# The second feed-forward of a macaron transformer block on 512 tokens at once

## The chip, the cores and the metric

The kernel runs on the 8 cores of one Trainium2 chip. Each core takes one sequence of 512 tokens, and the cores exchange nothing. The metric is the device time in microseconds of the slowest core.

## What is computed

For each sequence `x` (512 tokens x 128), a feed-forward, attention with an inner feed-forward, and the first feed-forward again with the same weights. The change touches only the last line:

```python
x = x + 0.5 * ffn(layernorm(x))
x = x + attn(layernorm(x))            # attention, then an inner gated feed-forward
x = x + 0.5 * ffn(layernorm(x))       # "second outer feed-forward"

def ffn(x):                           # weights are -1, 0 or 1; s are scales by output channel
    h = silu((x @ w1.T) * w1_s) * ((x @ w2.T) * w2_s)     # 128 -> 512
    h = gelu((h @ h1.T) * h1_s)                           # 512 -> 512
    h = gelu((h @ h2.T) * h2_s)                           # 512 -> 512
    return (h @ w3.T) * w3_s                              # 512 -> 128
```

## The kernel before

Everything is held transposed: channels on the 128 partitions, tokens along the free axis. The 512 hidden channels are four chunks of 128. The 512 tokens are two halves `j` of `SH` = 256. The same split serves as chunks of outputs (`c`) and chunks of the contraction, called keys (`k`).

**Number format.** A 32-bit activation is written as a high part (`HI`, in the format `F32R`, which TensorE takes in one pass) and a low part (`LO` = value - high). As the weights are exact in the high format, a product is two matmuls: weight x high, weight x low. `pe_gated_by_flag` and `pe_hidden` hold a second copy of these matmuls on the raw weights, behind a branch on a flag that is only taken for weights that are not exact; so each chunk begins with a COMPARE_AND_BRANCH on TensorE's queue.

**Stages of the second outer feed-forward**, `f2` with the layer name `"a"`:

1. `pe_xT` (L245) transposes the normalised tokens of a half into a PSUM bank. ScalarE writes the high part of `xT` (`act_xT`, L252), VectorE the low part (`dve_xT`, L259). For half 0, `act_xT_first` (L270) also writes an unsplit copy, from which `pe_gated_first` (L277) makes the gates of chunk 0.
2. Gates. For chunk `c` of half `j`, TensorE fills bank "a" (w1) and bank "u" (w2), two matmuls of 256 tokens each (L321, L322). ScalarE takes the Silu of "a" into `g` (L329), VectorE multiplies with "u" into `hf` (L351), ScalarE copies the high part into `H` (L335), and the low part is a subtract (L374): on GpSimd for chunks 0 and 1, on VectorE for chunks 2 and 3 (`dve_chunks`).
3. h1 (`pe_hidden`, L407): per half and output chunk, 8 matmuls of 256 tokens (4 keys x high, low) add up in one bank. The first chunk of a half waits for the low parts of that half. ScalarE applies Gelu twice, into the high part (L416) and into `g` (L418), and VectorE makes the low part (L424).
4. h2: the same matmuls on h1's output, then one Gelu into `hy` (L431).
5. `pe_out` (L441): the product with w3 in full 32-bit precision, one bank per half; VectorE adds it to `x` (L449), and SyncE stores the half.

**What sets the order.** Each engine has its own queue of instructions in the order in which the code below `with nc.Block()` lists them; semaphores tie the queues together. `last_uses()` lists the uses of PSUM banks in order. Ahead of each use, TensorE waits until the last reader of that bank is done (`pe_take`). Before the change the uses of this feed-forward go round banks 2 to 6, and `g` and `hf` have four slots of 256 tokens, so a writer waits for the low part of four chunks earlier (`wait_slot`).

TensorE's list for this feed-forward is: transposes of half 0; four matmuls on zeros to keep the clock (`pe_keep_clock`, L716); chunk 0 unsplit; chunk 1; transposes of half 1; chunks 2 and 3 of half 0; chunks 0 to 3 of half 1; h1 for both halves; h2 for both halves; the output product for both halves.

Of the kernel before, what the change touches and what calls it, by code (L numbers as in the profile page):

```python
# [18 lines left out]
F32 = mybir.dt.float32  # L19
# [4 lines left out]
ALU = mybir.AluOpType  # L24
# [3 lines left out]
P = 128  # L28
NCORES, S, D = 8, 512, 128
NT = S // P  # L30
HALVES = 2
# [89 lines left out]
def flat(v):  # L121
    return v.rearrange("p i d -> p (i d)")
# [84 lines left out]
class Ffn:  # L207
# [20 lines left out]
    def lo_of(self, key):  # L228
        return self.dve_lo if self.on_dve(key) else self.pool_lo
# [181 lines left out]
    def act_h1(self, act, j, c, scale):  # L411

        key = ("h1", j, c)
        bank = self.ring.bank(key, SH)
        self.ring.wait_filled(act, key)
        act.activation(self.b.H[:, j, 1, c, HI], bank, ACT.Gelu, scale=scale[:, c:c + 1]).then_inc(self.hi.sem, 1)  # L416
        self.wait_slot(act, key)
        act.activation(self.b.g[:, self.slot(key)], bank, ACT.Gelu,  # L418
                       scale=scale[:, c:c + 1]).then_inc(self.ring.read["act"], 1)
# [29 lines left out]
        self.nc.vector.tensor_tensor(flat(x), flat(x), out, ALU.add).then_inc(self.ring.reader((name, j)), 1)  # L449


def after_h2(j, k):
    return ("h2", j, k)

# [5 lines left out]
def gated_uses(layer, j, chunks, banks):  # L460
    uses = [((layer, kind, j, c), {"a": "act", "u": "dve"}[kind]) for c in chunks for kind in "au"]
    return [(name, reader, next(banks)) for name, reader in uses]


def hidden_uses(layer, j, chunks, banks):
    return [((layer, j, c), "act", next(banks)) for c in chunks]
# [20 lines left out]
def last_uses():  # L487

    ring = cycle([2, 3, 4, 5, 6])
    uses = [(("xT", "ia", 0), "dve", 0)] + gated_uses("ia", 0, range(2), ring)  # L490
    uses += [(("xT", "ia", 1), "dve", 1)] + gated_uses("ia", 0, range(2, KC), ring)
    uses += gated_uses("ia", 1, range(IY_AFTER), ring) + [(("iy", 0), "dve", 7)]
    uses += gated_uses("ia", 1, range(IY_AFTER, KC), ring) + [(("iy", 1), "dve", 1), (("xT", "a", 0), "dve", 0)]
    uses += gated_uses("a", 0, range(2), ring) + [(("xT", "a", 1), "dve", 7)] + gated_uses("a", 0, range(2, KC), ring)
    uses += gated_uses("a", 1, range(KC), ring)
    for layer in ("h1", "h2"):
        for j in range(HALVES):
            uses += hidden_uses(layer, j, range(KC), ring)
    return uses + [(("y", 0), "dve", 7), (("y", 1), "dve", 0)]


def max_units(g):
# [39 lines left out]
def build(nc, x_in, ffn_w12, ffn_h, ffn_w3, ffn_scales, ffn_s3, attn_qkvo, attn_w13, attn_w2, attn_norms,  # L542
          tables, out):
    with ExitStack() as ctx:
        def sem(name):
            return ctx.enter_context(nc.semaphore(name))
# [69 lines left out]

        f1 = Ffn(nc, fb, sem, "f1", A, ["a"], dve_chunks=(3,))
        f2 = Ffn(nc, fb, sem, "f2", C, ["ia", "a"], dve_chunks=(2, 3))
        ln = [Norms(nc, sb, sem, "ln0", exponent, 1.0, EPS),

              Norms(nc, sb, sem, "ln1", exponent, 1.0 + EPS, EPS * EPS),
# [86 lines left out]
        def act_table(act, function):  # L708

            act.activation(warm[:, :], ones[:, :], function)  # L710
# [289 lines left out]
        with nc.Block() as block:  # L1000
# [27 lines left out]
            @block.gpsimd  # L1028
            def _(pool):
                g.memset(exponent[:, :], -0.5)  # L1030
                g.memset(zeros[:, :], 0.0).then_inc(zeros_ready, 1)
                pool.wait_ge(zeros_ready, 1)
                g.affine_select(out=ident[:, :], in_=zeros[:, :], compare_op=ALU.not_equal, fill=1.0, base=0,
                                pattern=[[-1, P]], channel_multiplier=1).then_inc(ident_ready, 1)
                g.memset(q_cols[:, :, :, PADS].bitcast(F32), 0.0)
                g.memset(k_cols[:, :, :, M_COL:M_COL + 2].bitcast(F32), 1.0)
                g.memset(k_cols[:, :, :, M_COL + 2:].bitcast(F32), 0.0)
                g.memset(V[:, :, :, DK:DK + 1], 1.0)
                g.memset(V[:, :, :, DK + 1:], 0.0).then_inc(consts, 1)
                pool.wait_ge(consts, 1)  # L1040
                for j in range(HALVES):
                    ln[0].pool_factor(pool, j)
                weights_hi(pool, "h1a", g.tensor_copy, pool_hi)
                f1.pool_gated(pool, 0, [0])
                weights_hi(pool, "h1b", g.tensor_copy, pool_hi)
                f1.pool_gated(pool, 0, range(1, KC))
                f1.pool_gated(pool, 1)
                pool_constants(pool)
                for j in range(HALVES):
                    ln[1].pool_factor(pool, j)  # L1050

                    cols = slice(NTH * j, NTH * (j + 1))
                    g.tensor_scalar(lnorm_base[:, cols], ln[1].mv[:, cols, 1], 1.0, EPS, ALU.mult,
                                    ALU.add).then_inc(lnorm_step, 1)
                    pool.wait_ge(lnorm_step, j + 1)
                    g.tensor_tensor(lnorm[:, cols], lnorm_base[:, cols], exponent[:, :], ALU.pow).then_inc(lnorm_ready, 1)
                for i in range(NT):
                    pool_qk_lo(pool, i)
                for name in POOL_LO:
                    pool_weights_lo(pool, name)  # L1060
                for c in range(NG):
                    pool_mask(pool, c)
                for j in range(HALVES):
                    ln[2].pool_base(pool, j)
                    ln[2].pool_factor(pool, j)
                for j in range(HALVES):
                    ln[3].pool_factor(pool, j)
                for j in range(HALVES):
                    f2.pool_gated(pool, j)

            @block.scalar
            def _(act):
# [55 lines left out]
                f2.act_gated(act, 0, scales[:, 0], {1: lambda: f2.act_xT(act, "a", 1, None)})  # L1128
                f2.act_gated(act, 1, scales[:, 0], {KC - 1: lambda: act_table(act, ACT.Gelu)})
                for j in range(HALVES):  # L1130
                    for c in range(KC):
                        f2.act_h1(act, j, c, scales[:, 2])
                for j in range(HALVES):
                    for c in range(KC):
                        f2.act_h2(act, j, c, scales[:, 3])

            @block.vector
            def _(dve):
# [87 lines left out]
                f2.dve_gated(dve, 0, 0, scales[:, 1])  # L1226
                f2.dve_gated(dve, 0, 1, scales[:, 1])
                f2.dve_xT(dve, "a", 1, None)
                for j in range(HALVES):
                    for c in range(KC):  # L1230
                        if j > 0 or c > 1:
                            f2.dve_gated(dve, j, c, scales[:, 1])
                    f2.dve_gated_lo(dve, j, 2)
                    f2.dve_gated_lo(dve, j, 3)
                for j in range(HALVES):
                    for c in range(KC):
                        f2.dve_h1(dve, j, c)
                for j in range(HALVES):
                    f2.dve_out(dve, "y", j, xh[j])

            @block.tensor
            def _(pe):
# [114 lines left out]
                f2.pe_gated_first(pe, "a", W12)  # L1357
                f2.pe_gated_by_flag(pe, "a", 0, (w1, w2), (raw_w1, raw_w2), inexact_w, [1])
                f2.pe_xT(pe, "a", 1, ident[:, :])
                f2.pe_gated_by_flag(pe, "a", 0, (w1, w2), (raw_w1, raw_w2), inexact_w, range(2, KC))  # L1360
                f2.pe_gated_by_flag(pe, "a", 1, (w1, w2), (raw_w1, raw_w2), inexact_w)
                for layer, before, w, came, src, inexact_h in (("h1", "a", h1, raw_h1, 0, inexact_h1),
                                                                ("h2", "h1", h2, raw_h2, 1, inexact_h2)):
                    for j in range(HALVES):
                        f2.pe_hidden(pe, layer, j, before, w, came, src, inexact_h)
                for j in range(HALVES):
                    f2.pe_out(pe, "y", j, after_h2, w3s)


# [43 lines left out]
```

## Time and profile before

| what | us |
|---|---|
| median of 3 runs | 149.69 |
| lowest, highest of the 3 | 149.51, 150.01 |
| span of the profiled execution, slowest core | 147.4 |
| median less that span (what lies around it) | 2.3 |
| spans of the 8 cores | 146.0 to 147.4 |
| TensorE busy in the span | 132.0 |
| ScalarE, VectorE, GpSimd busy | 88.6, 82.2, 36.1 |

The span runs from the first to the last instruction on the core. The profiled execution's own device time is not listed apart from its span; the three runs above are unprofiled executions. PE is TensorE's matmul row, PEld its weight loads, which lie beside matmuls. DVE is VectorE, ACT ScalarE, POOL GpSimd. Matmul rows overlap: a row's duration runs from its first column to its last result, so the distance of two starts, not the duration, is what one matmul costs in a run of them. "issue" is time in which the engine waited for nothing that the profile shows.

### The profile page before, as it was taken

How to read it: one execution, taken by the hardware profiler on the slowest of the kernel's cores; microseconds unless marked ns; L12 is line 12 of the kernel's file. 1: busy time of each engine (PE TensorE's matmuls, PEld its weight loads, DVE VectorE, ACT ScalarE, POOL GpSimd, SP SyncE). 2: the span in 40 equal slices, each digit the busy share in tenths (PEclk: the TensorE clock that was granted, in tenths of full speed). 3: DMA queues.
4: the chain of work that ended last, by engine and by line, in shares of the span. 5: the costliest groups of instructions: out<-in, count | busy, mean ns of one | idle time of the engine just before them, and what ended most of it. 6: DMA issues, size and time to landing. Idle time of an engine off the chain costs nothing.

```text
span 147.4 us, 3256 instructions; the slowest of 8 cores (146.0 to 147.4 us)
## 1 busy us (share of the span) xinstructions
PE 132.0 (90%) x920; PEld 98.5 (67%) x920; DVE 82.2 (56%) x207; ACT 88.6 (60%) x196; POOL 36.1 (24%) x66
## 2 busy tenths in 40 slices
PE   4899799999869789999999999797699988999992
PEld 1268598999625465667557555445399755999992
DVE  1638568563577669989848911023564767453011
ACT  4027699642565599488728859673352258997520
POOL 6326530000473900013305114230300123300000
PEclk9999999999999999999999999999999999999999
DMA  3967106311000000000000000000000000000002
GB/s 89 206 210 242 40 7 158 117 46 46 29 0 2 0 4 2 0 0 0 7 0 0 0 4 0 0 4 0 0 2 4 0 0 7 0 4 4 4 0 71
DMA packets 2612, 4.84 MB, mean 33 GB/s; under 512 B 672, under 2 KB 1056, under 8 KB 2592
## 3 DMA queue, kind: packets, MB, share of 16 engines
q1 hardware_dynamic: 2448, 4.56, 10.9%
q8 instruction: 13, 0.21, 0.6%
q14 instruction: 7, 0.06, 0.1%
q10 hardware_dynamic: 144, 0.01, 0.1%
HBM read 4.30 MB, written 0.26 MB: 31 GB/s over the span
## 4 chain that ended last, share of the span: by engine, by line
PE 74%; DVE 8%; issue 7%; ACT 7%; DMA 2%; POOL 0%; DVEq 0%; ACTq 0%; POOLq 0%
PE psum L407 19%; PE psum L874 9%; PE psum L441 8%; PE psum L834 6%; PE psum L908 6%; PE psum L305 5%; PE psum L296 4%; PE psum L807 3%; PE psum L836 2%; ACT wide L819 2%; DMA x<-in_x 2%; PE psum L245 2%; PE psum L321 2%; PE psum L716 2%; PE psum L757 1%
## 5 line engine op out<-in xcount | busy, mean ns | idle before, releaser
L407 PE MATMUL psum<-wide,h 128*128 128x256 f32 x256 | 32.0, 285 | 0.8 <-issue 0.5
L407 PEld LDWEIGHTS psum<-wide,h 128*128 128x128 f32 x256 | 31.0, 191 | 1.6 <-issue 1.6
L843 DVE TENSOR_REDUCE neg_max<-psum 128x1 f32<-128x384 f32 (+3 forms) x44 | 25.7, 637 | 4.8 <-PE psum L836 4.3
L885 ACT ACTIVATE place<-psum 128x512 f32<-128x512 f32 x40 | 22.3, 616 | 9.8 <-PE psum L874 9.5
L896 POOL TENSOR_SCALAR_AFFINE_SELECT place<-place 128x512 f32<-128x512 f32 x16 | 10.0, 635 | 35.6 <-ACT place L885 35.6
L834 PE MATMUL psum<-wide,qT 128*128 128x512 f32 (+1 forms) x44 | 18.0, 427 | 0.7 <-ACT qT L813 0.4
L874 PE MATMUL psum<-qT,wide 128*128 128x384 f32 (+2 forms) x64 | 17.9, 355 | 0.5 <-ACT place L885 0.2
L716 PE MATMUL psum<-zero 128*128 128x512 bf16 x44 | 14.1, 448 | 1.9 <-DVE ones L1141 1.9
L177 POOL TENSOR_TENSOR ln_factor<-ln_base,exponent 128x2 f32<-128x2 f32 x8 | 5.5, 693 | 31.9 <-DVE ln_base L157 31.6
L431 ACT ACTIVATE hy<-psum,scales 128x256 f32<-128x256 f32 x16 | 7.6, 476 | 9.2 <-PE psum L407 8.9
L874 PEld LDWEIGHTS psum<-qT,wide 128*128 128x128 f32 x64 | 10.3, 192 | 3.4 <-issue 3.1
L836 PE MATMUL psum<-mask,ident 128*128 128x128 bf16 (+2 forms) x44 | 11.2, 254 | 0.0
L908 PE MATMUL psum<-place,V 128*16 128x256 f32 (+3 forms) x144 | 9.8, 404 | 1.1 <-ACT ctxs L925 1.1
L329 ACT ACTIVATE g<-psum,scales 128x256 f32<-128x256 f32 x16 | 7.3, 469 | 4.9 <-PE psum L305 3.2
L834 PEld LDWEIGHTS psum<-wide,qT 128*128 128x128 f32 x44 | 8.3, 189 | 2.8 <-issue 2.6
L424 DVE TENSOR_TENSOR wide<-g,wide 128x256 fp32r<-128x256 f32 x16 | 6.7, 424 | 5.9 <-ACT g L418 5.9
L449 DVE TENSOR_TENSOR x<-x,psum 128x256 f32<-128x256 f32 x6 | 2.5, 422 | 13.3 <-PE psum L441 13.3
L819 ACT ACTIVATE wide<-psum,tables 128x512 fp32r<-128x512 f32 x14 | 8.6, 714 | 1.7 <-PE psum L807 1.7
L305 PE MATMUL psum<-place,raw_w 128*128 128x256 f32 x32 | 8.8, 421 | 0.8 <-DVE hf L351 0.8
L374 POOL TENSOR_TENSOR wide<-hf,wide 128x256 fp32r<-128x256 f32 x10 | 7.1, 731 | 9.2 <-ACT wide L335 9.2
L716 PEld LDWEIGHTS psum<-zero 128*128 128x128 bf16 x44 | 4.8, 110 | 6.5 <-issue 4.6
L351 DVE SCALAR_TENSOR_TENSOR hf<-psum,scales,g 128x256 f32<-128x256 f32 x16 | 7.5, 480 | 2.9 <-ACT g L329 2.2
(112 smaller groups left out, 208.4 us busy)
## 6 DMA issues: line engine op xcount, KB each, us to landing
raw_h<-in_ffn_h SPq DMA_DIRECT2D x4, 512.0 KB, 5.3
raw_w<-in_ffn_w SPq DMA_DIRECT2D x2, 256.0 KB, 3.9
place<-in_attn_w SPq DMA_DIRECT2D x2, 256.0 KB, 3.4
x<-in_x SPq DMA_DIRECT2D x1, 256.0 KB, 3.0
w<-in_ffn_w SPq DMA_DIRECT2D x1, 256.0 KB, 2.7
wa<-in_attn_qkvo SPq DMA_DIRECT2D x1, 256.0 KB, 3.2
iw<-in_attn_w SPq DMA_DIRECT2D x1, 256.0 KB, 2.6
out_x<-x SPq DMA_DIRECT2D x2, 128.0 KB, 1.7
```

What stands on the lines that cost most here:

```text
L305: pe.matmul(bank, w[:, c * P:(c + 1) * P], self.b.xTw[:, j], start=True, stop=True).then_inc(self.ring.filled, 1)
L407: last = pe.matmul(bank, w[:, k, cols], self.b.H[:, j, src, k, dp], start=(k == 0 and dp == HI), stop=(k == KC - 1 and dp == LO))
L441: last = pe.matmul(bank[:, i * P:(i + 1) * P], self.b.hy[:, j, k, i * P:(i + 1) * P], w[:, k, :], start=(k == 0 and i == 0), stop=(k == KC ...
L716: pe.matmul(psum[:, bank, :], zeros.to_broadcast([P, P]), zeros.to_broadcast([P, S]), start=True, stop=True)
L819: last = act.activation(kz[:, HG * c + r], M.bank(("kT", c)), ACT.Copy, scale=rows[:, r:r + 1])
L834: pe.matmul(heads, qT[:, c, i * P:(i + 1) * P], kz[:, HG * c + r0:HG * c + r0 + n, 0:width], start=True, stop=False)
L836: pe.matmul(heads[:, :, i * P:width], ident16[:, :], mask16[:, :].unsqueeze(1).to_broadcast([P, n, P]), start=False, stop=True).then_inc(X ...
L843: v.tensor_reduce(neg_max[:, c % 2, i, r0:r0 + n], seen, AX_X, ALU.max, negate=True).then_inc(X.read["dve"], 1)
L874: last = pe.matmul(bank[:, col:col + S - j * P if j != 3 else S], kz[:, HG * c + r, j * P:(j + 1) * P], qT[:, c, j * P:S], start=True, sto ...
L885: act.activation(PT[:, c % 2, u], psum[:, score_bank(n), :], ACT.Exp, scale=SCALE).then_inc(exps, 1)
L896: g.affine_select(out=view, in_=view, compare_op=ALU.is_ge, fill=0.0, base=0, pattern=[[0, HG], [1, P]], channel_multiplier=-1).then_inc(m ...
L908: last = pe.matmul(psum[SLOT * r:SLOT * r + NV, bank, first:past], V[:, j, HG * c + r, :], PT[:, c % 2, u, at + first:at + past], start=(j ...
```

## The change

A new class `WideFfn` does the gates, h1, h2 and the output product of the second outer feed-forward; the first one keeps the old code. The gates are cut into six units of (chunk, tokens): "0f" and "1f" are chunks 0 and 1 for tokens 0 to 255 (front), "0b" and "1b" the same chunks for tokens 256 to 511 (back), "2" and "3" are chunks 2 and 3 for all 512 tokens. h1 has its four output banks open at once and adds keys as they come: key 0 and 1 in front and back parts of 256 tokens, keys 2 and 3 with 512. h2 works on 512 tokens throughout. `g`, `hf` move to the tile `place`, which is free by then and has room for all 512 tokens of 4 chunks, so `wait_slot` is gone. GpSimd makes the low parts of "0f", "1f" and "1b", VectorE those of "0b", "2", "3" and of h1. The transposes and the normalisation ahead of them stay as they are.

```diff
+    UNITS = {"0f": (0, slice(0, SH)), "1f": (1, slice(0, SH)), "0b": (0, slice(SH, S)), "1b": (1, slice(SH, S)),
+             "2": (2, slice(0, S)), "3": (3, slice(0, S))}
...
+    def pe_gate(self, pe, unit, weights, raws, inexact):
...
+            for bank, w in zip(banks, weights):
+                pe.matmul(bank, w[:, chunk], hi, start=True, stop=False)
+                pe.matmul(bank, w[:, chunk], lo, start=False, stop=True).then_inc(self.ring.filled, 1)
...
+    def pe_h1(self, pe, chunks, made, cols, w, raw, inexact, first=False, ends=False):
...
+            for k, units in made.items():
+                for unit in units:
+                    self.lo_of(unit).wait(pe, unit)
+                for c in chunks:
+                    for dp in (HI, LO):
+                        last = pe.matmul(banks[c][:, cols], weights[:, k, c * P:(c + 1) * P], read(self.H[:, 0, k, dp, cols]),
+                                         start=(first and k == min(made) and dp == HI),
+                                         stop=(ends and k == max(made) and dp == LO))
...
@@ last_uses @@
-    uses += gated_uses("a", 0, range(2), ring) + [(("xT", "a", 1), "dve", 7)] + gated_uses("a", 0, range(2, KC), ring)
-    uses += gated_uses("a", 1, range(KC), ring)
-    for layer in ("h1", "h2"):
-        for j in range(HALVES):
-            uses += hidden_uses(layer, j, range(KC), ring)
-    return uses + [(("y", 0), "dve", 7), (("y", 1), "dve", 0)]
+    ring = cycle([2, 3, 4, 5])
+    uses += gate_uses(UNITS_BEFORE_XT, ring) + [(("xT", "a", 1), "dve", 7)] + gate_uses(UNITS_AFTER_XT, ring)
+    uses += [(("h1", c), "act", bank) for c, bank in enumerate((6, 1, 0, 7))]
+    uses += [(("h2", c), "act", next(ring)) for c in range(KC)]
+    return uses + [(("y", 0), "dve", 6), (("y", 1), "dve", 1)]
...
@@ scalar @@
+                for unit in UNITS_BEFORE_XT:
+                    f2w.act_silu(act, unit, scales[:, 0])
+                f2.act_xT(act, "a", 1, None)
+                for unit in UNITS_BEFORE_XT:
+                    f2w.act_gate_hi(act, unit)
+                for units in (("0b", "1b"), ("2", "3")):
+                    for unit in units:
+                        f2w.act_silu(act, unit, scales[:, 0])
+                    for unit in units:
+                        f2w.act_gate_hi(act, unit)
+                act_table(act, ACT.Gelu)
...
@@ vector @@
+                f2w.dve_gate(dve, "0b", scales[:, 1])
+                f2w.dve_gate(dve, "1b", scales[:, 1])
+                f2w.gate_lo(dve, v, "0b")
+                f2w.dve_gate(dve, "2", scales[:, 1])
+                f2w.dve_gate(dve, "3", scales[:, 1])
+                f2w.gate_lo(dve, v, "2")
+                f2w.gate_lo(dve, v, "3")
...
@@ tensor @@
-                f2.pe_gated_by_flag(pe, "a", 0, (w1, w2), (raw_w1, raw_w2), inexact_w, range(2, KC))
-                f2.pe_gated_by_flag(pe, "a", 1, (w1, w2), (raw_w1, raw_w2), inexact_w)
-                for layer, before, w, came, src, inexact_h in (("h1", "a", h1, raw_h1, 0, inexact_h1),
-                                                                ("h2", "h1", h2, raw_h2, 1, inexact_h2)):
-                    for j in range(HALVES):
-                        f2.pe_hidden(pe, layer, j, before, w, came, src, inexact_h)
...
+                C.wait_read(pe, ("xT", "a", 1))
+                f2w.pe_gate(pe, "0b", (w1, w2), W12, inexact_w)
+                f2w.pe_gate(pe, "1b", (w1, w2), W12, inexact_w)
+                f2w.pe_h1(pe, chunks, {0: ["0f"]}, front, h1, raw_h1, inexact_h1, first=True)
+                f2w.pe_h1(pe, chunks, {1: ["1f"]}, front, h1, raw_h1, inexact_h1)
+                f2w.pe_gate(pe, "2", (w1, w2), W12, inexact_w)
+                f2w.pe_gate(pe, "3", (w1, w2), W12, inexact_w)
+                f2w.pe_h1(pe, chunks, {0: ["0b"]}, back, h1, raw_h1, inexact_h1)
+                f2w.pe_h1(pe, chunks, {1: ["1b"]}, back, h1, raw_h1, inexact_h1)
+                f2w.pe_h1(pe, [0, 1], {2: ["2"]}, both, h1, raw_h1, inexact_h1)
+                f2w.pe_h1(pe, [0, 1], {3: ["3"]}, both, h1, raw_h1, inexact_h1, ends=True)
+                for c in (2, 3):
+                    f2w.pe_h1(pe, [c], {2: ["2"], 3: ["3"]}, both, h1, raw_h1, inexact_h1, ends=True)
+                f2w.pe_h2(pe, chunks, [0], h2, raw_h2, inexact_h2, first=True)
+                f2w.pe_h2(pe, chunks, [1], h2, raw_h2, inexact_h2)
+                for c in chunks:
+                    f2w.pe_h2(pe, [c], [2, 3], h2, raw_h2, inexact_h2, ends=True)
```

On TensorE, behind the transposes of half 1, the queue before goes on with the gates of chunk 2 of half 0 (the rows on `raw_w` are the branch not taken; seven such chunks stand in a row, then 16 blocks of h1 and h2):

```order
L245 MATMUL psum<-ident,xn 128x128 x2
L312 COMPARE_AND_BRANCH
...
L318 UNCONDITIONAL_BRANCH
...
L394 COMPARE_AND_BRANCH
L399 MATMUL psum<-wide,raw_h 128x256 x8
L394 UNCONDITIONAL_BRANCH
L407 MATMUL psum<-wide,h 128x256 x8
L402 UNCONDITIONAL_BRANCH
```

The same place on TensorE in the changed kernel, from the gates of "1b" through h1's key 1 (front) to the gates of "2":

```order
L484 MATMUL psum<-xT,w 128x256
L485 MATMUL psum<-xT,w 128x256
L482 UNCONDITIONAL_BRANCH
L537 COMPARE_AND_BRANCH
...
L531 MATMUL psum<-wide,h 128x256 x8
L539 UNCONDITIONAL_BRANCH
L478 COMPARE_AND_BRANCH
...
L484 MATMUL psum<-xT,w 128x512
L485 MATMUL psum<-xT,w 128x512
```

The blocks of eight h1 matmuls on 256 tokens now stand between gates, and chunks 2 and 3 of the gates behind them are 512 wide.

On ScalarE, the queue before, from the second Silu to the table load's `warm` instruction and h1:

```order
L329 ACTIVATE g<-psum,scales 128x256 x2
L252 ACTIVATE xT<-psum 128x256
L335 ACTIVATE wide<-hf 128x256
L329 ACTIVATE g<-psum,scales 128x256
...
L710 ACTIVATE warm<-ones 128x1
L335 ACTIVATE wide<-hf 128x256 x2
L416 ACTIVATE wide<-psum,scales 128x256
L418 ACTIVATE g<-psum,scales 128x256
```

and in the changed kernel:

```order
L497 ACTIVATE place<-psum,scales 128x256 x2
L252 ACTIVATE xT<-psum 128x256
L511 ACTIVATE wide<-place 128x256 x2
...
L497 ACTIVATE place<-psum,scales 128x512 x2
L511 ACTIVATE wide<-place 128x512 x2
L863 ACTIVATE warm<-ones 128x1
L545 ACTIVATE wide<-psum,scales 128x512
L546 ACTIVATE place<-psum,scales 128x512
```

The table load with its `warm` instruction moves behind the last two copies of the high part; Silu and copies come in pairs of units, and from "2" on every pass takes 512 tokens.

## Rows read from the trace of the kernel before

Durations and starts are in microseconds unless marked ns; a window's row gives its length, then busy time and instructions of each engine.

**Rows 1.** The page, parts 1 and 4: busy time, and the chain that ended last by engine.

```profile
PE 132.0 (90%) x920; PEld 98.5 (67%) x920; DVE 82.2 (56%) x207; ACT 88.6 (60%) x196; POOL 36.1 (24%) x66
...
PE 74%; DVE 8%; issue 7%; ACT 7%; DMA 2%; POOL 0%; DVEq 0%; ACTq 0%; POOLq 0%
```

**Rows 2.** Windows, core 7: gates, then h1 and h2.

```profile
core 7: us, PE busy (x) PEld busy (x) DVE busy (x) ACT busy (x) POOL busy (x), PEclk, DMA share, GB/s
117.68:125.63 7.95, 6.28 (x35) 4.62 (x35) 5.47 (x16) 5.39 (x16) 2.66 (x4) 1.00 0.01 3
125.63:141.08 15.45, 15.45 (x129) 15.45 (x130) 4.99 (x12) 11.93 (x28) 0.88 (x2) 1.00 0.01 3
```

**Rows 3.** Timeline, TensorE: start us, us, instructions [idle before <- releaser].

```profile
117.68 1.10 PE L277 MATMUL psum<-place,raw_w 128*128 128x256 f32 x4
119.18 0.36 PE L321 MATMUL psum<-xT,w 128*128 128x256 f32 x1 [0.40 <-issue]
...
119.99 0.41 PE L245 MATMUL psum<-ident,xn 128*128 128x128 f32 x2
120.54 0.36 PE L321 MATMUL psum<-xT,w 128*128 128x256 f32 x1
...
121.92 0.36 PE L321 MATMUL psum<-xT,w 128*128 128x256 f32 x1 [0.16 <-issue]
...
122.47 0.36 PE L321 MATMUL psum<-xT,w 128*128 128x256 f32 x1
...
125.63 15.61 PE L407 MATMUL psum<-wide,h 128*128 128x256 f32 x128 [0.34 <-issue]
141.08 3.74 PE L441 MATMUL psum<-w3s,hy 128*128 128x128 f32 x32
```

**Rows 4.** Groups by shape, 117 us on: busy us, mean ns of one.

```profile
L329 ACT ACTIVATE g<-psum,scales 128x256 f32<-128x256 f32 x8 | 3.6, 467 | 1.6 <-PE psum L322 0.8 <-PE psum L277 0.7
...
L716 PE MATMUL psum<-zero 128*128 128x512 bf16 x4 | 1.0, 380 | 0.0
```

**Rows 5.** Timeline, score stage: matmuls, then weight loads.

```profile
63.49 0.47 PE L874 MATMUL psum<-qT,wide 128*128 128x512 f32 x1
63.80 0.40 PE L834 MATMUL psum<-wide,qT 128*128 128x512 f32 x1
...
63.57 0.19 PEld L834 LDWEIGHTS psum<-wide,qT 128*128 128x128 f32 x1
```

**Rows 6.** Timeline, VectorE and GpSimd.

```profile
118.24 0.42 DVE L259 TENSOR_TENSOR xT<-psum,xT 128x256 fp32r<-128x256 f32 x1
...
120.98 0.42 DVE L259 TENSOR_TENSOR xT<-psum,xT 128x256 fp32r<-128x256 f32 x1
...
121.33 1.43 POOL L374 TENSOR_TENSOR wide<-hf,wide 128x256 fp32r<-128x256 f32 x2 [2.20 <-ACT wide L335]
```

**Rows 7.** Groups by shape, whole span, 512 columns.

```profile
L813 ACT ACTIVATE qT<-psum 128x512 fp32r<-128x512 f32 x8 | 4.9, 617 | 1.2 <-PE psum L807 1.2
...
L723 DVE SCALAR_TENSOR_TENSOR w3s<-w,s 128x512 f32<-128x512 f32 x1 | 0.7, 685 | 0.0
```

**Rows 8.** Timeline, ScalarE.

```profile
126.00 1.28 ACT L710 ACT_TABLE_LOAD   x1
...
128.02 0.46 ACT L416 ACTIVATE wide<-psum,scales 128x256 fp32r<-128x256 f32 x1
128.38 0.46 ACT L418 ACTIVATE g<-psum,scales 128x256 f32<-128x256 f32 x1
```

**Rows 9.** Windows, core 7, two thin stretches.

```profile
118.78:121.92 3.14, 2.35 (x14) 1.82 (x15) 2.07 (x6) 2.04 (x7) 0.94 (x2) 1.00 0.00 0
...
102.00:106.00 4.00, 2.61 (x13) 1.30 (x13) 1.72 (x5) 1.77 (x9) 1.76 (x4) 1.00 0.00 0
```

**Rows 10.** Timeline, TensorE, the kernel's start.

```profile
1.94 4.42 PE L716 MATMUL psum<-zero 128*128 128x512 bf16 x10 [1.94 <-DVE ones L1141]
...
8.33 2.02 PE L305 MATMUL psum<-place,raw_w 128*128 128x256 f32 x4
```

More of the change, by code:

```diff
@@ L452, in after_h2 @@
+UNITS_BEFORE_XT, UNITS_AFTER_XT = ["0f", "1f"], ["0b", "1b", "2", "3"]
 def after_h2(j, k):
@@ L462, in gated_uses, with gate_uses @@
     return [(name, reader, next(banks)) for name, reader in uses]
+def gate_uses(units, banks):
+    return [((kind, unit), {"a": "act", "u": "dve"}[kind], next(banks)) for unit in units for kind in "au"]
 def hidden_uses(layer, j, chunks, banks):
@@ L618, in build @@
         f2 = Ffn(nc, fb, sem, "f2", C, ["ia", "a"], dve_chunks=(2, 3))
+        w2H = wide[:, :].rearrange("p (n k w s) -> p n k w s", n=2, k=KC, w=2)
+        w2g, w2hf = (place[:, n * KC * S:(n + 1) * KC * S].rearrange("p (c s) -> p c s", c=KC) for n in range(2))
+        w2hy = fb.hy[:, :, :, :].rearrange("p j k s -> p (j k s)").rearrange("p (k s) -> p k s", k=KC)
+        f2w = WideFfn(nc, sem, "f2w", C, fb.xT, w2H, w2g, w2hf, w2hy, ["0f", "1f", "1b"], ["0b", "2", "3"])
         ln = [Norms(nc, sb, sem, "ln0", exponent, 1.0, EPS),
@@ L1067, in _ @@
                     ln[3].pool_factor(pool, j)
-                for j in range(HALVES):
-                    f2.pool_gated(pool, j)
+                for unit in ("0f", "1f", "1b"):
+                    f2w.gate_lo(pool, g, unit)
             @block.scalar
@@ L1127, in _ @@
                 f2.act_xT(act, "a", 0, None)
[L1128 to L1135, printed above, removed]
+                for unit in UNITS_BEFORE_XT:
[9 more added lines that the diff above has]
+                act_table(act, ACT.Gelu)
+                for c in range(KC):
+                    f2w.act_h1(act, c, scales[:, 2])
+                for c in range(KC):
+                    f2w.act_h2(act, c, scales[:, 3])
             @block.vector
@@ L1356, in _ @@
                 pe_keep_clock(pe, "xT a")
-                f2.pe_gated_first(pe, "a", W12)
-                f2.pe_gated_by_flag(pe, "a", 0, (w1, w2), (raw_w1, raw_w2), inexact_w, [1])
-                f2.pe_xT(pe, "a", 1, ident[:, :])
-                f2.pe_gated_by_flag(pe, "a", 0, (w1, w2), (raw_w1, raw_w2), inexact_w, range(2, KC))
-                f2.pe_gated_by_flag(pe, "a", 1, (w1, w2), (raw_w1, raw_w2), inexact_w)
-                for layer, before, w, came, src, inexact_h in (("h1", "a", h1, raw_h1, 0, inexact_h1),
-                                                                ("h2", "h1", h2, raw_h2, 1, inexact_h2)):
-                    for j in range(HALVES):
-                        f2.pe_hidden(pe, layer, j, before, w, came, src, inexact_h)
+                front, back, both, chunks = slice(0, SH), slice(SH, S), slice(0, S), range(KC)
@@ L1366, in _ @@
+                for c in (2, 3):
+                    f2w.pe_h1(pe, [c], {2: ["2"], 3: ["3"]}, both, h1, raw_h1, inexact_h1, ends=True)
+                f2w.pe_h2(pe, chunks, [0], h2, raw_h2, inexact_h2, first=True)
+                f2w.pe_h2(pe, chunks, [1], h2, raw_h2, inexact_h2)
+                for c in chunks:
+                    f2w.pe_h2(pe, [c], [2, 3], h2, raw_h2, inexact_h2, ends=True)
                 for j in range(HALVES):
-                    f2.pe_out(pe, "y", j, after_h2, w3s)
+                    f2w.pe_out(pe, j, w3s)
```

119 lines of the change are left out of this document (107 added, 12 removed).

## The prediction

> **What bounds the kernel now.** I began with the page: TensorE is busy for 132.0 of 147.4 us, and the chain that ended last is its work for 74% of the span [rows 1]. So a change counts by what it does to TensorE's row. The windows of the last layer come next [rows 2]. The reader is to see two stages. In the first, the gates of the second feed-forward (117.68 to 125.63), TensorE is busy for 6.28 of 7.95 us, and VectorE and ScalarE for 5.47 and 5.39: three engines pass small tiles to each other. In the second, h1 and h2 (125.63 to 141.08), TensorE is busy for all of 15.45 us, and ScalarE and VectorE have time left. The first stage loses time in waits, the second is bound by matmul issue alone. The clock is at its upper level, 2.4 GHz, in both.
>
> The timeline of TensorE [rows 3] gives the places. The transposes of token half 1 stand at 119.99. The gates for chunks 2 and 3 of half 0 start at 120.54, those of half 1 at 121.92. Layer h1 and h2 are one run of 128 matmuls from 125.63, and the output product starts at 141.08: (141.08 - 125.63) / 128 = 0.121 us from one matmul of 256 tokens to the next.
>
> **The price of a matmul.** The change makes one matmul of 512 tokens out of two of 256 with the same weights. The pair costs 2 x 0.121 = 0.24 us. For 512 tokens no two matmuls of this kind stand back to back in the trace, so I bound it. From below: the four clock-keeping matmuls of 512 columns (bf16, the weights stay) take 1.03 us with 0.380 for one [rows 4], so (1.03 - 0.38) / 3 = 0.216 apart. From above: the pair, 0.24. Nearest is a score matmul of 512 columns in the same number format [rows 5]: the weight load of the matmul behind it starts at 63.57 and that matmul at 63.80. In the h1 run a weight load starts as its predecessor begins to stream, and so I read these 0.23 us as the time that 512 columns stream. I take 0.23. The whole step in that row, 63.49 to 63.80, is 0.31, as the weight load is not hidden there; that is a rival.
>
> The Trainium skill's page "TensorE: Matmul & The Clock Gate" (section Back-to-back issue gap) puts the distance at columns / 2.4 GHz plus 2.5 ns: by estimate 109 ns for 256 and 216 for 512 columns, so that joining would save next to nothing. It speaks against the change; the trace disagrees for 256 columns, with 0.121 in place of 0.109, and the measurement decides. Its 216 for 512 columns, set against the measured 0.24, would give the lower bound's time.
>
> **The change part by part.** Times are those of the profiled core.
>
> 1. *Up to the transposes of half 1* nothing moves: chunk 0 unsplit (117.68), chunk 1 of half 0 (119.18), transposes (119.99) [rows 3]. The same instructions stand ahead of them on all engines.
>
> 2. *TensorE has nothing to do from 120.40 to 121.92.* The gates of chunks 2 and 3 now take all 512 tokens and stand later, so the eight matmuls at 120.54 to 121.7 are gone from here. Next is chunk 0 of half 1, which needs the low part of xT for half 1. VectorE writes it at 120.98 + 0.42 = 121.40 [rows 6]. For half 0 the same subtract ended at 118.24 + 0.42 = 118.66 [rows 6] and the first matmul behind it ran at 119.18 [rows 3]: 0.52 later, with the branch on the flag in between. So it starts at 121.40 + 0.52 = 121.92, the very time at which half 1 began before. What left this stretch costs nothing now; it comes back below.
>
> 3. *The gates of chunks 0 and 1 for half 1*: blocks of four matmuls stand 0.55 apart (121.92 and 122.47) [rows 3]. Two blocks: to 123.02.
>
> 4. *h1, keys 0 and 1 on the first 256 tokens*, 16 matmuls x 0.12 = 1.92: to 124.94. GpSimd's low part of chunk 0 is made from 121.33 on, two in 1.43 us [rows 6], so both are there by 122.76. In before, TensorE did only gates here and waited several times; this work fills that time.
>
> 5. *The gates of chunks 2 and 3 on 512 tokens*, 8 x 0.23 = 1.84: to 126.78. Their banks were read by 124.0 (silu and product of chunk 1, half 1, each some 0.5, from 122.95 on).
>
> 6. *h1, keys 0 and 1 on the last 256*, 1.92: to 128.70. VectorE and GpSimd have their low parts by about 125.2.
>
> 7. *Key 2* waits for gating of chunk 2 with 512 tokens. A ScalarE pass is 0.47 for 256 columns [rows 4] and 0.62 for 512 as a copy [rows 7]; I take 0.67 for Silu and Gelu. VectorE needs 0.69 for 512 [rows 7]. Bank "a" of chunk 2 is full at 125.60; Silu of chunks 2 and 3 end at 126.37 and 127.29; copies of the high part at 127.9 and 128.8; VectorE's two products at 127.2 and 128.1, its two low parts at 128.7 and 129.55. TensorE wants chunk 2 at 128.70 and gets it at about 128.85: a wait of 0.15. Chunk 3 is wanted at 129.77 and is ready. h1 ends at 128.85 + 16 x 0.23 = 132.53.
>
> 8. *h2* needs h1's outputs. The Gelu table load (1.28) [rows 8] and a first short use of it come after 128.8, so ScalarE is free at 130.3; output 0 is full at 130.43. Two Gelu passes of 256 stand 0.36 apart [rows 8]; with 0.2 more for 512, 0.56. Output 0's low part is ready at 130.5 + 1.2 + 0.7 = 132.45, output 1's at 133.6, the last at 135.85. They are wanted at 132.53, 134.37 and 136.67. All in time, the first by 0.1. h2 is 32 x 0.23 = 7.36: to 139.89.
>
> 9. *Output product*: as before, 32 passes, 3.74 us. Its last key needs the last Gelu, done at about 140.9; the product reaches it 1.3 us in, at 141.2. In before half 0's Gelu was long done. The store behind it is unchanged.
>
> The output product starts at 139.89 in place of 141.08: **1.2 us earlier**. By parts: 56 pairs joined (8 in the gates, 16 in h1, 32 in h2) x (0.24 - 0.23) = 0.6, and the rest is waiting in the gate stage now filled with h1. The profiled execution has a span of 147.4 us, 2.3 below the median of 149.69; what lies around the span does not change. So 149.69 - 1.2 = **148.5 us**. With 0.216 for 512 columns the walk ends at 139.1 and gives 147.7; with 0.24 it ends at 140.5 and gives 149.1.
>
> **Rivals.**
>
> *The clock falls (slower).* Between 118.78 and 121.92 TensorE was busy for 2.35 of 3.14 us; with the matmuls from 120.54 on gone it is about 1.2, and 1.5 us of it is one idle piece. The thinnest stretch I found at 2.4 GHz is 102 to 106, with 2.61 of 4 us [rows 9], 65% against some 38%; there and ahead of chunk 0 (the four clock-keeping matmuls) the kernel fills its waits, which it does not do here. If the clock goes to 1.2 GHz at about 122, matmuls cost double, as at the kernel's start: four passes of an unsplit 256-column product take 2.02 us at 8.33 [rows 10] and 1.10 at 117.68 [rows 3]. The ten filler matmuls at the start took 4.42 us, 0.44 each, so they ran at the lower level throughout [rows 10]. A stretch of that length at half speed loses 2.2 us: 149.69 - 1.2 + 2.2 = 150.7. It decides against the change as soon as more than 2.4 us run at the lower level, on any one of eight cores, as the slowest counts. For it: nothing this thin was seen to pass. Against: the idle piece is short. The Trainium skill's page named above (section HAM oscillation) warns of idle gaps between bursts of matmuls; by it the case is a real one, while no row of this trace shows a fall behind a gap.
>
> *No gain.* 512 columns cost as much as the pair, and the wider passes make chunk 2 late by another 0.3 to 0.6 us: 149.1 to 149.6. Every wait of step 7 passes ScalarE and VectorE twice with nothing beside it for TensorE to do. Against: the slack in step 8 is 0.8 for all but the first output.
>
> *The lower bound holds*: 0.216, and 147.7.
>
> *The weight load is not hidden* at 512 columns: 0.31 for each of 56, 4.5 us more than forecast, 153. Against it: in the score stage a mask matmul in another format stands in between, and in the h1 run each load of the next weights lies beside the matmul before.
>
> That the change does not do what it says can be left out: the instruction order shows the 512-wide rows.
>
> **How the numbers follow.** Forecast 0.62, lower bound 0.11, no gain 0.11, clock 0.12, weight load 0.04. A measurement of this kernel tells apart some 0.3%, 0.45 us. Faster by more: forecast, lower bound and part of "no gain", 0.76; within it 0.10; slower 0.14. The range takes the first three cases with some room: 147.4 to 149.6.
>
> **What the profile would show.** Right: TensorE idle from 120.4 to 121.9 with the clock at 1.00; gates of chunk 2 at 124.9; 512-column matmuls 0.23 apart; a wait of 0.1 to 0.2 ahead of key 2; h2 as one run without idle time, 7.4 us long; output product at 139.9. Wrong: a granted clock below 1 after 121; ScalarE or VectorE named as releaser inside h2; a distance of 0.216 or 0.24.

## The result, and the profile after

| | median, us | runs |
|---|---|---|
| changed kernel | 150.75 | 20 |
| kernel before | 149.66 | 20 |

The ratio is 1.0061, with a 95% interval from 1.0047 to 1.0076: the change makes the kernel **slower by 0.6%**, about 0.9 us. The forecast was 148.5, and the measured time lies outside its range. (Executions in which a whole die was disturbed, one of these 20, are left out of the ratios and of the counts of cores below.)

The page of the slowest core, 3, has nearly the same work as before [rows 1], and one new sign: in the row of the granted clock, slice 34 reads 6.

```profile
PE 132.4 (89%) x864; PEld 96.8 (65%) x864; DVE 81.4 (55%) x200; ACT 86.4 (58%) x180; POOL 35.4 (24%) x65
...
PEclk9999999999999999999999999999999996999999
```

The spans and mean clocks of all cores say where it comes from. Before, all eight were at 0.998 to 1.000; now six are at 0.988 or 0.989:

```profile
core 0: 147.1 us, clock 1.000
core 1: 148.5 us, clock 0.989
core 2: 148.0 us, clock 0.988
core 3: 149.1 us, clock 0.989
core 4: 145.5 us, clock 1.000
core 5: 148.3 us, clock 0.988
core 6: 147.6 us, clock 0.988
core 7: 148.5 us, clock 0.989
```

The windows of core 3, cut at the steps of the forecast (transposes of half 1; gates of chunks 0 and 1, back; h1 keys 0 and 1, front; gates of chunks 2 and 3; rest of h1; h2). Columns are as in the windows before [rows 2]; the number ahead of the DMA share is the granted clock.

```profile
120.54:122.63 2.09, 0.41 (x3) 0.17 (x3) 1.12 (x3) 1.40 (x4) 0.75 (x2) 1.00 0.00 0
122.63:123.93 1.30, 1.23 (x8) 1.05 (x9) 0.05 (x1) 0.69 (x2) 0.67 (x1) 1.00 0.00 0
123.93:127.41 3.48, 3.48 (x16) 3.48 (x17) 1.34 (x3) 1.11 (x3) 0.73 (x1) 0.51 0.02 7
127.41:129.26 1.85, 1.85 (x9) 1.52 (x9) 0.25 (x1) 0.88 (x2) 0.00 (x0) 1.00 0.00 0
129.26:135.37 6.11, 5.97 (x33) 4.75 (x32) 3.24 (x5) 5.46 (x9) 0.00 (x0) 1.00 0.01 3
135.37:142.71 7.34, 7.34 (x33) 6.08 (x33) 2.08 (x3) 4.57 (x8) 0.00 (x0) 1.00 0.01 2
```

And those of core 4, which kept its clock, for the same steps:

```profile
118.46:120.55 2.09, 0.41 (x3) 0.17 (x3) 1.13 (x3) 1.39 (x4) 0.75 (x2) 1.00 0.00 0
120.55:121.85 1.30, 1.23 (x8) 1.05 (x9) 0.05 (x1) 0.69 (x2) 0.67 (x1) 1.00 0.00 0
121.85:123.83 1.98, 1.98 (x16) 1.98 (x17) 1.34 (x3) 1.10 (x3) 0.41 (x1) 1.00 0.04 12
123.83:125.67 1.84, 1.84 (x10) 1.51 (x9) 0.25 (x1) 0.88 (x2) 0.33 (x1) 1.00 0.00 0
125.67:131.78 6.11, 5.98 (x34) 4.76 (x32) 3.24 (x5) 5.46 (x9) 0.00 (x0) 1.00 0.01 3
131.78:139.13 7.35, 7.35 (x32) 6.08 (x33) 2.08 (x3) 4.54 (x8) 0.00 (x0) 1.00 0.01 2
```

The reader is to see the third row of each: the same 16 matmuls of h1 take 3.48 us on core 3, at a mean granted clock of 0.51, and 1.98 us on core 4 at 1.00. All other rows agree within 0.01. A granted clock of 0.5 is the level of 1.2 GHz. The difference of 1.50 us is the whole difference in this part between these two cores, one that fell and one that did not. Ahead of it, on both, TensorE was busy for 0.41 of 2.09 us. The wider stretch on core 4, from the end of chunk 0's gates on, to be held against the same stretch before with 2.35 of 3.14 us [rows 9]:

```profile
117.33:120.55 3.22, 1.12 (x6) 0.73 (x7) 1.88 (x5) 1.56 (x5) 1.03 (x3) 1.00 0.00 0
```

Over the cores of this profiled execution, the time from the transposes of half 1 to the output product is 20.67, 20.67 and 20.69 us on cores 0, 4 and 6, and 21.61 to 22.17 us on the five others. The later the clock fell, the more it cost: 0.94 us on core 5, where the fall began 1.5 us behind the transposes, and 1.50 us on core 3, where it began 3.5 us behind them. Before the change this time was 21.09 to 21.10 on all eight. Core 6 shows a mean of 0.988 too, but its fall lies at the start of the kernel and not here.

So two things happened: where the clock holds, the change gains 0.43 us; and behind the idle piece it falls on most cores, for 0.9 to 1.5 us. The time is that of the slowest of eight, and so the fall decides. In the 19 executions that count, the profiled one among them, 123 of 152 cores had a mean clock below 0.995; as on core 6, a few of these will be falls at the start.

The matmuls of 512 tokens, in the timeline of core 4:

```profile
123.83 0.40 PE L484 MATMUL psum<-xT,w 128*128 128x512 f32 x1
124.06 0.40 PE L485 MATMUL psum<-xT,w 128*128 128x512 f32 x1
...
131.78 7.52 PE L563 MATMUL psum<-wide,h 128*128 128x512 f32 x32
```

They start 0.23 apart at 123.83 and 124.06, and the 32 of h2 take 139.13 - 131.78 = 7.35 us, 0.230 each.

### The profile page after: what moved, and what is told of

It is laid out like the page before. It is cut to its first block, busy times and chain, and to the rows that moved or that the text cites. A ratio compares the mean times of both kernels' runs of the same rounds, so it can differ in the third digit from the quotient of the medians.

```text
span 149.1 us, 3069 instructions; the slowest of 8 cores (145.5 to 149.1 us)
## 1 busy us (share of the span) xinstructions
PE 132.4 (89%) x864; PEld 96.8 (65%) x864; DVE 81.4 (55%) x200; ACT 86.4 (58%) x180; POOL 35.4 (24%) x65
## 4 chain that ended last, share of the span: by engine, by line
PE 71%; issue 8%; DVE 7%; ACT 7%; DMA 2%; POOL 1%; DVEq 0%; ACTq 0%; POOLq 0%
PE psum L1027 9%; PE psum L407 8%; PE psum L987 7%; PE psum L531 6%; PE psum L1061 6%; PE psum L441 5%; PE psum L563 5%; PE psum L296 4%; PE psum L960 3%; DMA x<-in_x 2%; PE psum L585 2%; PE psum L989 2%; PE psum L305 2%; ACT wide L972 2%; PE psum L869 2%
## 5 line engine op out<-in xcount | busy, mean ns | idle before, releaser
L407 PE MATMUL psum<-wide,h 128*128 128x256 f32 x128 | 16.4, 286 | 0.5 <-ACT g L418 0.3
L407 PEld LDWEIGHTS psum<-wide,h 128*128 128x128 f32 x128 | 15.6, 191 | 1.1 <-issue 1.1
L531 PE MATMUL psum<-wide,h 128*128 128x256 f32 (+1 forms) x48 | 9.6, 365 | 0.2
L531 PEld LDWEIGHTS psum<-wide,h 128*128 128x128 f32 x48 | 8.3, 234 | 1.2 <-issue 0.7
L989 PEld LDWEIGHTS psum<-mask,ident 128*128 128x128 bf16 x44 | 4.2, 96 | 6.9 <-issue 4.7
L1107 DVE RECIPROCAL recip<-psum 128x16 f32<-128x16 f32 (+1 forms) x5 | 1.2, 238 | 13.5 <-PE psum L1090 11.5
L305 PEld LDWEIGHTS psum<-place,raw_w 128*128 128x128 f32 x32 | 6.5, 214 | 2.5 <-issue 1.7
```

The costliest lines, as they stand in the source:

```text
L305: pe.matmul(bank, w[:, c * P:(c + 1) * P], self.b.xTw[:, j], start=True, stop=True).then_inc(self.ring.filled, 1)
L407: last = pe.matmul(bank, w[:, k, cols], self.b.H[:, j, src, k, dp], start=(k == 0 and dp == HI), stop=(k == KC - 1 and dp == LO))
L531: last = pe.matmul(banks[c][:, cols], weights[:, k, c * P:(c + 1) * P], read(self.H[:, 0, k, dp, cols]), start=(first and k == min(made) a ...
L989: pe.matmul(heads[:, :, i * P:width], ident16[:, :], mask16[:, :].unsqueeze(1).to_broadcast([P, n, P]), start=False, stop=True).then_inc(X ...
```

## The experiments

Three theories went in. **A**: the clock falls since TensorE does too little behind the transposes of half 1, and by itself the change gains a little. **B**: the clock falls for some other cause. **C**: the wide passes themselves make it slower. Times in the text "transposes to output product" run from the second row of transposes (L245) to the first matmul of the last product, core by core. The times of the kernel before are those run beside each experiment; the changed kernel itself was not run again, so an experiment is held against it by the two ratios, or by the times of single cores.

### Six clock-keeping matmuls in the hole

```diff
                 f2.pe_xT(pe, "a", 1, ident[:, :])
+                pe_keep_clock(pe, "hole", 6)        # 6 matmuls on zeros into bank 6
                 C.wait_read(pe, ("xT", "a", 1))
```

> The changed kernel with six clock-keeping matmuls of 512 columns (0.216 us each, 1.3 us) in the idle piece behind the transposes of token half 1. Theory A, the clock falls because of that thin stretch: all eight cores keep 1.00, the time from the transposes to the output product is 20.7 us on each, as on the cores that kept the clock in the changed kernel (20.67; before 21.1), and the median is 0.4 us under before, 149.2. Theory B, the clock falls for another cause and the thin stretch is a bystander: five or six cores still fall for 3.4 us, median about 150.7. Theory C, the wide passes themselves made it slower: clock kept, but over 149.7.

Measured: 148.85 us against 149.25 for the kernel before, run beside it, ratio 0.9964 (0.9948 to 0.9981). Transposes to output product: 20.65 to 20.70 on all eight cores. 3 of 88 cores had a mean clock below 0.995, against 123 of 152. Timeline, core 4, where the six fillers take the time in which TensorE waits for VectorE's low part:

```profile
119.93 0.41 PE L245 MATMUL psum<-ident,xn 128*128 128x128 f32 x2
120.18 1.47 PE L869 MATMUL psum<-zero 128*128 128x512 bf16 x6
122.02 0.38 PE L484 MATMUL psum<-xT,w 128*128 128x256 f32 x1 [0.37 <-issue]
```

Theory A holds, in the share of cores, in the time of a core and in the total, 0.4 us under before. B and C fall. The fillers compute nothing and turn +0.6% into -0.4%.

### Three of them

The same with `"hole": 3`.

> Half the dose: three clock-keeping matmuls (0.65 us) behind the transposes, so that TensorE still idles for some 1.0 us. Theory A with the share of activity as the cause: fewer cores fall than in the changed kernel (there 6 or 7 of 8), perhaps none; median between 149.2 and 150.7. If only the one idle piece counts, three are as good as six.

Measured: 149.11 us, ratio 0.9986 (0.9968 to 1.0005). 4 of 72 cores below 0.995, none of them in the profiled execution. So half the dose already keeps the clock on nearly all cores, though TensorE still idles for 1.02 us at a stretch. This does not say which counts, the time without matmuls at a stretch or the share of the time: fillers change both, and an idle piece of this length was nothing new. The kernel before holds one of 1.11 us in its attention, and its clock stays at 1.00 there (core 7):

```profile
95.88 0.84 PE L908 MATMUL psum<-place,V 128*16 128x256 f32 x16 [1.11 <-ACT ctxs L925]
```

Transposes to output product is 20.83 to 20.88, 0.2 more than with six or with none; TensorE stands 0.18 longer ahead of h1's key 3. Why three fillers should move that was not found. The interval of the ratio includes 1, so a gain is not shown for this version.

### The hole alone, in the kernel before

```diff
                 f2.pe_xT(pe, "a", 1, ident[:, :])
+                C.wait_read(pe, ("xT", "a", 1))
                 f2.pe_gated_by_flag(pe, "a", 0, (w1, w2), (raw_w1, raw_w2), inexact_w, range(2, KC))
```

> The kernel before, with one wait added: TensorE waits for the low part of xT of half 1 ahead of the gates of chunks 2 and 3 of half 0. Nothing is joined, nothing reordered. Theory A: the hole of 1.4 us behind the transposes comes in, and with it the fall of the clock on most cores: 1.4 us for the wait plus about 1.3 for the fall, 152.2 to 152.6. Theory C: no fall, 151.0.

Measured: 150.95 us, ratio 1.0112 (1.0084 to 1.0141). 23 of 32 cores below 0.995. Half of the expectation held: with nothing joined and nothing reordered, the same idle piece, 1.68 us, brings the fall, on cores 0, 4, 5 and 6 of the profiled execution (core 3 fell at the start). The other half failed: the total is 1.7 us over before, and 1.55 of it is the wait, as a core that did not fall takes 22.64 us in place of 21.09. The fall on top of it costs little. Core 0 fell, core 2 did not; their windows for the transposes, the stretch of the fall in the gates, and h1 with h2:

```profile
119.27:121.36 2.09, 0.41 (x3) 0.20 (x3) 1.15 (x3) 0.91 (x3) 0.73 (x1) 1.00 0.00 0
...
122.90:126.30 3.40, 3.40 (x15) 2.89 (x13) 2.31 (x6) 2.68 (x8) 1.08 (x2) 0.50 0.03 7
126.30:141.90 15.60, 15.60 (x131) 15.46 (x130) 5.13 (x12) 12.07 (x29) 1.04 (x2) 1.00 0.02 3
```

```profile
118.61:120.70 2.09, 0.41 (x2) 0.20 (x3) 1.15 (x3) 0.92 (x3) 0.72 (x1) 1.00 0.00 0
...
122.20:125.60 3.40, 2.70 (x15) 1.79 (x14) 2.36 (x6) 2.68 (x8) 1.08 (x2) 1.00 0.03 7
125.60:141.20 15.60, 15.40 (x128) 15.40 (x129) 5.13 (x12) 12.12 (x29) 1.08 (x2) 1.00 0.01 3
```

The middle row of each is the same 3.40 us of gates: core 0 at a clock of 0.50 is busy for all of it, core 2 at 1.00 for 2.70. Transposes to output product is 22.62 on core 0 and 22.64 on core 2. In the old gate stage TensorE waits for ScalarE and VectorE (windows in [rows 2]: 6.28 of 7.95 us busy), so a fall fills waits. In the changed kernel the same stretch holds h1's matmuls back to back, and there it is paid. It was not free everywhere in the gate stage: on cores 5 and 6, where the fall began 2.5 and 1.9 us behind the transposes (3.6 and 3.4 on cores 0 and 4), it cost 0.15 and 0.45.

### The hole filled with gates

The gates of chunks 2 and 3 in halves again; those of the front half stand in the hole, and h1 by key lies between the others. With them, GpSimd takes over the low part of "0b" from VectorE, and the gates and h2 go round the banks in another order. The last lines of the cut are shortened.

```diff
-    "2": (2, slice(0, S)), "3": (3, slice(0, S))
+    "2f": (2, slice(0, SH)), "3f": (3, slice(0, SH)), "2b": (2, slice(SH, S)), "3b": (3, slice(SH, S))
...
                 f2.pe_xT(pe, "a", 1, ident[:, :])
+                pe_gate 2f, 3f
                 C.wait_read(pe, ("xT", "a", 1))
-                pe_gate 0b, 1b;  h1 key 0, 1 front;  pe_gate 2, 3 (512)
+                pe_gate 0b;  h1 key 0 front;  pe_gate 1b;  h1 key 1 front;  pe_gate 2b, 3b
```

> The changed kernel with its gates of chunks 2 and 3 cut into halves again, those of half 0 back in the stretch behind the transposes, and h1 by key on the front half in between; h1 keys 2 and 3 and h2 stay 512 wide. The hole is filled with useful work: eight matmuls of 256 leave the path and eight of 512 (1.84 us) become eight of 256 (0.96). Theory A: clock 1.00 on all cores, transposes to output product 19.8 us (20.7 less 0.9), median 148.4. Theory C: no better than 149.7.

Measured: 148.35 us, ratio 0.9932 (0.9906 to 0.9958). None of 56 cores below 0.995. Transposes to output product is 20.15 to 20.19, not 19.8. Timeline, core 3:

```profile
120.78 0.39 PE L485 MATMUL psum<-xT,w 128*128 128x256 f32 x1
...
122.31 0.39 PE L485 MATMUL psum<-xT,w 128*128 128x256 f32 x1 [0.28 <-ACT place L498]
...
123.67 1.18 PE L532 MATMUL psum<-wide,h 128*128 128x256 f32 x8 [0.62 <-DVE place L505]
```

The gates fill the hole from 120.78 on. What is missing of the expected gain stands at 123.67: 0.62 idle, released by VectorE, which had a bank to read (the last gates matmul ahead of it started at 122.77). The last experiment takes that up.

### What joining gives by itself

The kernel with six fillers, each matmul of h2 cut into two of 256 tokens on the same weights.

```diff
-    last = pe.matmul(banks[c], weights[...], read(self.H[:, 1, k, dp]), ...)
+    for n in range(HALVES):
+        part = slice(n * SH, (n + 1) * SH)
+        last = pe.matmul(banks[c][:, part], weights[...], read(self.H[:, 1, k, dp, part]), ...)
```

> The changed kernel with the six clock-keeping matmuls, and each of the 32 matmuls of h2 on 512 tokens cut into two of 256 with the same weights. It measures the joining by itself. By the distances in the traces (0.120 for 256, 0.229 for 512) h2 takes 7.7 us in place of 7.35, and the median is 0.35 us over that of the kernel with the six fillers alone (148.85). If joining saved nothing, both are the same; if the second matmul on the same weights went at 0.109, h2 would be 7.0.

Measured: 149.59 us, ratio 0.9991 (0.9966 to 1.0016), against 0.9964 for the fillers alone, which ran at another time on another chip. The two intervals overlap, so the totals alone do not show the difference; the cores do. Transposes to output product is 21.08 to 21.11 us on all eight, 0.4 over the 20.65 to 20.70 with the fillers alone. 6 of 96 cores had a mean clock below 0.995. Timeline, core 1, h2 and the start of the output product:

```profile
132.75 7.91 PE L565 MATMUL psum<-wide,h 128*128 128x256 f32 x64
140.49 0.72 PE L588 MATMUL psum<-w3s,hy 128*128 128x128 f32 x5
```

h2 is 140.49 - 132.75 = 7.74 us, 0.121 for each of 64; with 32 wide ones it was 7.34 to 7.38 on the cores of the changed kernel. Joining saves 0.38 us over 32 pairs, 0.012 a pair: a small gain, and the one that was forecast. And with the clock held and h2 in halves this part takes as long as before the change (21.09 to 21.10). So what the change gains where the clock holds is the joining in h2; the rest of it, the 24 pairs joined in the gates and h1 included, gains nothing.

### The gates of chunks 2 and 3 earlier

The kernel with six fillers, two lines exchanged:

```diff
                 pe_gate 0b, 1b;  h1 key 0 front
-                h1 key 1 front;  pe_gate 2, 3
+                pe_gate 2, 3;  h1 key 1 front
```

> The changed kernel with the six clock-keeping matmuls, and the gates of chunks 2 and 3 issued ahead of h1's key 1 (front) in place of behind it. The chain silu, product, high copy, low part of chunk 2 gets 0.96 us more of cover. If the wait ahead of key 2 (0.26 us above the pitch in the changed kernel) is that chain, it goes, and the time from transposes to output product falls from 20.67 to 20.3 to 20.4; median 148.5. If the wait is a cost of restarting a block, nothing changes.

Measured: 148.55 us, ratio 0.9929 (0.9904 to 0.9954). Transposes to output product is 20.33 to 20.40 on all cores, 0.3 less than with the fillers alone. 5 of 72 cores had a mean clock below 0.995. Timeline, core 1:

```profile
123.49 1.19 PE L531 MATMUL psum<-wide,h 128*128 128x256 f32 x8
124.52 0.43 PE L484 MATMUL psum<-xT,w 128*128 128x512 f32 x1
...
126.38 6.69 PE L531 MATMUL psum<-wide,h 128*128 128x256 f32 x40
133.10 3.20 PE L563 MATMUL psum<-wide,h 128*128 128x512 f32 x13
```

From 126.38 on h1 runs as one piece up to h2; the wait ahead of key 2 is gone. It was the chain of ScalarE and VectorE on chunk 2, not a cost of the block's start. In the changed kernel VectorE's part of that chain, on core 4, with the subtract that ends the hole as the first row and h1's first low part as the last:

```profile
119.46 0.42 DVE L259 TENSOR_TENSOR xT<-psum,xT 128x256 fp32r<-128x256 f32 x1
...
126.34 0.75 DVE L504 SCALAR_TENSOR_TENSOR place<-psum,scales,place 128x512 f32<-128x512 f32 x1 [0.17 <-ACT place L497]
127.01 0.69 DVE L516 TENSOR_TENSOR wide<-place,wide 128x512 fp32r<-128x512 f32 x1
...
130.94 0.69 DVE L550 TENSOR_TENSOR wide<-place,wide 128x512 fp32r<-128x512 f32 x1 [2.33 <-ACT place L546]
```

The low part of chunk 2 is done at 127.01 + 0.69 = 127.70, while TensorE's next matmul was due at 127.58 and ran at 127.84. So 0.12 of the wait is the chain, and 0.14 passes from the end of the subtract to the matmul; both go when the low part is there in time.

### Gates in the hole, and another order of h1's output chunks

```diff
-                pe_h1(chunks, key 0, front, first=True)
+                pe_h1([2, 3], key 0, front, first=True)      # banks 0 and 7
+                pe_h1([0, 1], key 0, front, first=True)      # banks 6 and 1, used by the gates of "2f"
```

> The kernel with the hole filled by gates of half 0, and h1's key 0 (front) issued for output chunks 2 and 3 first and for 0 and 1 behind them. There TensorE stood 0.9 us between two matmuls, released by VectorE, which had to read the product bank of chunk 2 before h1 could take it. If that bank is the wait, 0.4 to 0.5 us of it go: transposes to output product 19.8 in place of 20.18, median 147.9. If it is the low part of key 0, nothing changes. Clock 1.00 everywhere in either case.

Measured: 148.05 us, ratio **0.9888** (0.9857 to 0.9919). Transposes to output product is 19.78 to 19.81 on all eight cores. The clock did not stay at 1.00 everywhere: 3 of 48 cores had a mean below 0.995. The one in the profiled execution fell at the kernel's start (last section). Timeline, core 1:

```profile
119.69 0.41 PE L245 MATMUL psum<-ident,xn 128*128 128x128 f32 x2
...
121.72 0.38 PE L485 MATMUL psum<-xT,w 128*128 128x256 f32 x1 [0.28 <-ACT place L498]
...
122.31 1.47 PE L532 MATMUL psum<-wide,h 128*128 128x256 f32 x8
...
132.12 7.52 PE L564 MATMUL psum<-wide,h 128*128 128x512 f32 x32
139.48 2.73 PE L586 MATMUL psum<-w3s,hy 128*128 128x128 f32 x23
```

h1's key 0 follows the gates of "0b" at once (122.31). The wait was the bank, as expected, and 0.38 us of it went. This is the version to keep: 1.1% under the kernel before, and 1.7% under the changed one by the two ratios (0.9888 / 1.0061).

## Why the prediction was wrong

**The step that failed is step 2, where what left the stretch behind the transposes "costs nothing now".** The forecast put the loss of clock behind it at nothing; it was 0.9 to 1.5 us on each core that fell there, against a gain of 0.43. The prediction knew the possibility as its first rival: "The clock falls" had its place, its mechanism, its sign and nearly its time (150.7; measured 150.75), and a chance of 0.12. The row that should have weighed more was there: 65% over 4 us was the thinnest stretch seen at 2.4 GHz [rows 9] (61% over 3.2 us), and the stretch to come was worked out at 38% (measured, 1.12 of 3.22 us, 35%).

I held against it that the idle piece is short. Yet at a forecast 1.5 us it was longer than any in the kernel before behind its first 8 us, where the longest is the 1.11 us shown above. The experiment with three fillers left an idle piece of 1.0 us and kept the clock, the one with the bare hole of 1.7 us lost it on 23 of 32 cores. These runs do not separate the length of the idle piece from the share of busy time. The section of the Trainium skill that the prediction names there ("TensorE: Matmul & The Clock Gate", section HAM oscillation) tells of longer gaps than this one, so it could not decide between forecast and rival; the runs do. A total over eight cores is that of the slowest: with four of five cores falling, it is nearly certain that one of them decides.

**The gain was mis-sized too.** It is the second term that was off: 1.2 us forecast, 0.43 measured on a core that keeps its clock. So without the fall too the forecast of 148.5 would have been too low, by an estimated 0.6 us (149.66 times the 0.9964 of the version with six fillers is 149.1).

**The rival's sum was right by luck, through two errors that cancel.** It set a gain of 1.2 against a loss of 2.2, a net loss of 1.0. Measured, it is a gain of 0.43 against a loss of at most 1.50, a net loss of at most 1.07.

**The sum of the forecast, step by step**, against core 4:

| step | forecast, us | core 4, us |
|---|---|---|
| transposes of half 1 to gates of half 1 (step 2) | 1.93 | 2.09 |
| gates, chunks 0 and 1, back (3) | 1.10 | 1.30 |
| h1, keys 0 and 1, front (4) | 1.92 | 1.98 |
| gates, chunks 2 and 3 (5) | 1.84 | 1.84 |
| rest of h1 (6, 7) | 5.75 | 6.11 |
| h2 (8) | 7.36 | 7.35 |
| sum | 19.90 | 20.67 |

- *The price of a matmul held*: 0.230 for 512 tokens, read from a single score matmul. The bound of 0.216 from the fillers did not apply. The Trainium skill ("TensorE: Matmul & The Clock Gate", section Back-to-back issue gap) has a formula by which 512 columns take 216 ns and 256 take 109, for a matmul by itself, and names about 131 ns for 512 in a stream with weight loads. These runs show 230 and 120 in this format, so the trace disagrees with all three.
- *h2 held to 0.01*: once it had started, no wait stood inside it.
- *Steps 2 and 3 were too short by 0.36 together.* TensorE's first matmul ran 0.67 behind VectorE's subtract (119.46 + 0.42 = 119.88 to 120.55), not 0.52. I took the distance from the old code; the new `pe_gate` waits for both banks ahead of the branch. That this is the cause is argued from the code, no run took it apart. And the first h1 block stands 0.35 behind the last gate matmul (121.50 to 121.85) where a pitch is 0.12: by the code it waits for four banks ahead of the branch and for a low part behind it. Which of them costs the time was not taken apart either.
- *Step 7 was too short by 0.36.* The wait ahead of key 2 was forecast at 0.15 and measured at 0.26 over the pitch; the matmul behind it comes another 0.08 late (0.31 to the next in place of 0.23), its weight load beside nothing; and h2 starts 0.2 late for h1's first low part, where step 8 saw a margin of 0.1. The exchange of gates and key 1 took 0.3 of this away.
- *No gain* happened in part. Its price for 512 columns was wrong, but chunk 2 did come late, and with the clock held the estimated 149.1 is the lower end of that rival. *The weight load is not hidden* is real for the first matmul behind a wait only, 0.31 in place of 0.23.

Where the gain of the change went, then: 0.6 us was to come from joining. 0.38 is measured in h2's 32 pairs; at the same rate it is an estimated 0.67 for all 56. The filled waits of the gate stage were to give another 0.6. By that estimate they took some 0.2 instead: the hole, once used by eight gate matmuls, is empty, and that work comes back at its full price behind it, with new waits. The version with gates in the hole shows it: 20.15 to 20.19 us in place of 20.67, and 19.8 with the other order of h1's chunks.

## What to carry to other kernels

Before moving matmuls out of a wait, ask what they kept awake: this stretch had no fillers since it had work, and it needed them once the work was gone. Hold such a place, by its busy share and by its longest idle piece, against those that kept the clock in the same kernel; a place thinner and longer than all of them is a risk that has to be tried. Count the time by the slowest core. A fall is paid where matmuls stand back to back behind it: in a stage that waits for other engines it cost 0 to 0.45 us, against 0.9 to 1.5. And useful work in a hole beats fillers: 20.15 to 20.19 us against 20.65 to 20.70 on every core (ratios 0.9932 and 0.9964).

## What the runs showed of the hardware

A fall was found at the start of the kernel too, where it is not the change's doing. This window is of core 0 of the last version, in the kernel's first gates:

```profile
8.40:11.80 3.40, 3.35 (x9) 2.73 (x10) 2.07 (x3) 0.47 (x1) 1.04 (x1) 0.51 0.83 254
```

So a mean clock of 0.988 says that a core fell, not where; the windows say where. In the kernel before, run beside the experiments, 19 of 344 cores showed a mean below 0.995, which is no rarer than the 3 of 88 and 4 of 72 with fillers.

In the gates stage of the kernel before, with the hole, half the clock cost two cores of four nothing at all (22.62 and 22.65 us against 22.64), which I had not expected, and the two others 0.15 and 0.45 us.
